# Zero fills of the row table issued by ScalarE instead of SyncE, in an attention and mixture-of-experts kernel

**Profiler page.** One profiled execution on the slowest core, in us unless ns is written; L12 is line 12 of the kernel. 1 busy time (PEld: TensorE's weight loads), 2 busy tenths in 40 slices (PEclk: granted clock), 3 DMA queues, 4 the chain that ended last, 5 costly groups with the idle time before them and its releaser, 6 DMA issues.

```text
span 1414.8 us, 18384 instructions; the slowest of 8 cores (1380.1 to 1414.8 us)
## 1 busy us (share of the span) xinstructions
PE 956.6 (68%) x5632; PEld 483.8 (34%) x5632; DVE 563.9 (40%) x1332; ACT 416.7 (29%) x833; POOL 261.7 (19%) x270
## 2 busy tenths in 40 slices
PE   2449999537064091799779999845987999898300
PEld 1114444213032040344334445422543554454100
DVE  2115565233041050555255555552432433333287
ACT  1023444314022040344344444411221222222143
POOL 8000000000000000000400000013543554343262
PEclk9679999869577596799989999966999999999755
DMA  9999999999999999722600000681267215415485
GB/s 149 164 167 155 115 115 133 136 138 136 137 143 133 139 132 158 251 84 84 230 30 31 31 30 17 193 283 30 66 241 238 71 51 201 135 56 194 166 252 194
DMA packets 63183, 191.35 MB, mean 135 GB/s; under 512 B 15214, under 2 KB 15470, under 8 KB 60528
## 3 DMA queue, kind: packets, MB, share of 16 engines
q0 software_dynamic: 39968, 125.39, 49.1%
q1 hardware_dynamic: 23120, 64.77, 14.6%
HBM read 342.95 MB, written 98.30 MB: 312 GB/s over the span
## 4 chain that ended last, share of the span: by engine, by line
PE 45%; another core or an unknown queue 18%; issue 8%; DMA 8%; DVE 7%; ACT 6%; DVEq 5%; ACTq 2%; POOL 1%; POOLq 0%
PE PA L385 16%; PE PA L485 5%; PE PC L659 4%; PE PD L660 4%; DMA WORK<-xr,idx 3%; PE T L348 3%; DMA BIG<-wk 2%; PE PA L635 2%; PE PA L637 2%; PE PB L635 2%; PE PB L637 2%; ACT WORK L735 2%; DMA BIG<-wit,widx 2%; ACTq L734 1%
## 5 line engine op out<-in xcount | busy, mean ns | idle before, releaser
L385 PE MATMUL PA<-BIG,WORK 128*128 128x512 bf16 x1536 | 373.3, 392 | 75.2 <-DVE WORK L913 31.4
L385 PEld LDWEIGHTS PA<-BIG,WORK 128*128 128x128 bf16 x1536 | 148.3, 101 | 252.5 <-issue 113.6
L468 PE MATMUL PB<-WORK 128*128 128x512 bf16 x64 | 25.7, 401 | 192.6 <-DVE BIG L936 192.6
L485 PE MATMUL PA<-BIG,WORK 128*128 128x512 bf16 x512 | 125.7, 389 | 9.2 <-issue 8.1
L659 PE MATMUL PC<-BIG,WORK 128*128 128x512 bf16 x312 | 121.6, 390 | 1.4 <-ACT WORK L832 1.4
L272 POOL DMA_DIRECT2D xptm<-x x1 | 0.6, 558 | 653.8 <-DMA xr<-xptm 653.8
L660 PE MATMUL PD<-BIG,WORK 128*128 128x512 bf16 x312 | 121.2, 389 | 0.0
L943 DVE SCALAR_TENSOR_TENSOR WORK<-PA,WORK 128x512 f32<-128x512 f32 x32 | 21.9, 683 | 209.2 <-DMA WORK<-x 192.4
L348 PE MATMUL T<-idbf_s,WORK 128*128 128x128 bf16 x880 | 70.3, 225 | 43.1 <-DMA WORK<-xr,idx 38.3
L828 ACT ACTIVATE WORK<-WORK 128x1024 bf16<-128x1024 f32 x39 | 41.2, 1057 | 165.4 <-DVE WORK L1170 165.4
L348 PEld LDWEIGHTS T<-idbf_s,WORK 128*128 128x128 bf16 x880 | 60.3, 101 | 70.5 <-issue 47.1
(11 more groups left out here) (196 smaller groups left out, 1576.6 us busy)
## 6 DMA issues: line engine op xcount, KB each, us to landing
xr<-xptm SPq DMA_DIRECT2D x16, 2048.0 KB, 54.4
wit<-win POOLq DMA_DIRECT2D x8, 2048.0 KB, 326.8
wot<-wout POOLq DMA_DIRECT2D x8, 2048.0 KB, 346.1
WORK<-x SPq DMA_DIRECT2D x16, 512.0 KB, 7.0
out<-BIG SPq DMA_DIRECT2D x16, 512.0 KB, 3.9
BIG<-wit SPq DMA_DIRECT2D x3, 2304.0 KB, 19.7
BIG<-wot SPq DMA_DIRECT2D x3, 2304.0 KB, 19.0
BIG<-wv POOLq DMA_DIRECT2D x1, 4096.0 KB, 57.3
```

Of the source, the lines that this page charges most:

```text
L385: i = e.matmul(dst, xfm[:, cs(c)], W[:, base + c * stride:base + c * stride + 512], start=(c == 0), stop=(c == 7))
L468: e.matmul(PB[:, 0:512], kd[:, h * 256:h * 256 + 128], v_[:, cs(h, 512)], start=True, stop=True)
L485: i = e.matmul(PAH[half], ogT[:, cs(cc)], W3[:, cc * 1024 + half * 512:cc * 1024 + half * 512 + 512], start=(cc == 0), stop=(cc == 15))
```

**Old kernel.**

| | us |
|---|---|
| time, median of 3 runs | 1427.86 |
| lowest and highest | 1415.40, 1439.14 |
| the profiled execution, its own time | 1416.33 |
| its span, slowest core (the cores: 1380.1 to 1414.8) | 1414.8 |
| TensorE busy with matmuls | 956.6 (68%) |
| VectorE busy | 563.9 (40%) |
| ScalarE busy | 416.7 (29%) |

**Reference program.**

```python
# x: (8, 2048, 1024) float32; per layer
q, k, v = x @ Wq, x @ Wk, x @ Wv           # 4 heads, DK = 256, DV = 512
gk = log_sigmoid(x @ Wgk + bgk) / 16
o  = chunk_simple_gla(q, k, v, gk)          # gated linear attention with a running state S
o  = o * rsqrt(mean(o * o) + EPS) * gnorm_w * silu(x @ Wg)
x  = layernorm(x + o @ Wo)
# mixture of experts: 8 experts, the best 2 of each token
probs = softmax(x @ router_w); top_p, top_e = top_k(probs, 2)
y  = gelu(x @ w_in[e] + b_in[e]) @ w_out[e] + b_out[e]     # for both experts of a token
x  = layernorm(x + sum(top_p * y))
```

**Modification.** The 16 fills leave SyncE's loop over x tiles (they stood after the loads of tiles 2 to 9) and are issued by ScalarE in tiles 0 to 7, two in each, between `softplus(t + 1)` and `rms(t, 1)`. Their source, destination, size and semaphore are the same.

```diff
 def sync_engine(e):
     ...
                 e.dma_start(out=xf, in_=x_h[cs(t), :]).then_inc(s["x_in"], 16)
-                if 2 <= t < 10:
-                    for a in (2 * (t - 2), 2 * (t - 2) + 1):
-                        e.dma_start(out=xr[a * 1024:(a + 1) * 1024, :].rearrange("(a p) c -> p a c", p=128),
-                                    in_=zero.unsqueeze(1).broadcast_to([128, 8, 1024])).then_inc(s["d_fill"], 16)
                 if t == NT - 2:
 def act_engine(e):
     ...
                 rms(t, 0)
                 if n < NT:
                     softplus(n)
+                if t < 8:
+                    for a in (2 * t, 2 * t + 1):
+                        e.dma_start(out=xr[a * 1024:(a + 1) * 1024, :].rearrange("(a p) c -> p a c", p=128),
+                                    in_=zero.unsqueeze(1).broadcast_to([128, 8, 1024])).then_inc(s["d_fill"], 16)
                 rms(t, 1)
                 if n < NT:
                     decays(n)
```

**Estimate beforehand.** The prediction took the DMA engines, and through them the x tiles, as the bound. Stalls of about 257 us against 192.4 us of removed wait gave 65 us, of which 45 were taken: 1428 + 45, about 1473 us, range 1420 to 1515.

**After the run.** Change in run time: +3.6%.

| | before | after |
|---|---|---|
| median, us | 1421.63 (4 runs) | 1471.10 (4 runs) |
| lowest and highest, us | 1412.61, 1439.14 | 1467.07, 1499.30 |
| profiled execution, its own time, us | 1416.33 | 1499.30 |
| span of core 5 in it, us | 1381.8 | 1455.1 |
| ratio | | 1.0364, 95% interval 1.0287 to 1.0441 |

The change makes the kernel slower by 3.6%. The profiled execution after was one of the slower ones that the chip shows now and then, here on cores 0 to 3, and the ratio leaves such executions out; so the rows of after are read from core 5, on the other, undisturbed die (cores 4 to 7), and stand beside core 5 of before.

The account below looks back on a forecast made before the run.

Parts of the forecast that it names:

- x gets its own queue, and the wait of 192.4 us goes: VectorE's wait for x tiles, 192.4 us in four tiles, is removed, as x gets SyncE's queue to itself.
- ScalarE is held, and VectorE and TensorE stop with it: Fills stand between two rms steps; while they hold ScalarE, no head is normalised, and VectorE and TensorE stop.
- The size of a hold, and where: Stalls from ScalarE's fills: 7 us in tile 0, near 44 in each of tiles 1 to 5, some 30 in tile 6.
- The 84 us: Time for a pair of fills under load, taken from about 94 us for two fills and an x tile.
- The discount from 65 to 45 us: Of 65 us net loss, 45 us taken: fewer stalls may be needed at the end if the queue holds more.
- the 1428 us of the forecast: Time of the kernel before the change, to which the forecast added 45 us.
- The way to the other side: ScalarE's queue takes pairs without holding it, the x wait vanishes: about 1236 us; faster by over 2% had chance 0.18.

**Why the prediction was right, and which terms were off.**

The prediction was 1473 us, range 1420 to 1515, slower; measured were 1471.10 us and a ratio of 1.0364 (1.0287 to 1.0441).

**The cause.** While GpSimd's table loads keep the DMA engines full, a pair of fills (4 MB) needs about 89 us to drain, and a free tile takes 40 us. The queue takes in about two fills (4.0 to 4.5 MB were left in it at the end of each long hold); beyond that the engine that issues is held. The change put ScalarE there: on core 5 it was held 263.6 us in its issues, where before VectorE had waited 191.8 us for x tiles behind the same fills. With ScalarE issuing the same pairs two tiles later it was held 206.0 us, and the kernel took 1423.43 us, the same as before (1.0009, interval 0.9965 to 1.0052). So the 50 us come from the pairs' standing in tiles 0 to 7 instead of 2 to 9: one more of them needs a long hold before the loads end. With the fills left on SyncE and only the x loads moved to ScalarE, both waits went and it took 1233.92 us; with ScalarE issuing one fill in a tile instead of two, from tile 0 on, it was held 36.9 us and the kernel took 1267.50 us. So neither the fills' sharing the DMA engines with the loads nor ScalarE as their issuer cost the time by itself; an engine on the critical path standing behind a full queue did.

**x gets its own queue, and the wait of 192.4 us goes.** Right. After the change VectorE has no wait for x at `res`, and x landed after 5.4 us (median) and 16.0 us (longest), where on core 0 the longest had been 81.7 us before. The Trainium skill, "DMA: Bandwidth & Descriptors", section "Queues, rings and completion order", says that SP and ACT each own one queue row with a ring on each of the same 16 DMA engines, and that an engine takes packets from the rows in turn. The trace agrees: 2100 packets of GpSimd's queue passed beside 2103 of the fill queue, and x went by them.

**ScalarE is held, and VectorE and TensorE stop with it.** Right. In the first long hold TensorE worked 7.44 us of 51, at a granted clock of 0.62, nearer to the level of 1.2 GHz (0.5) than to that of 2.4 GHz. The Trainium skill, "DMA: Bandwidth & Descriptors", section "Issuing engines are not separate DMA queues", says that issuing from several engines only saves the sequencer's time, which is "usually small relative to the DMA itself". Here a pair took the sequencer 1.00 us once the loads were over, but up to 53.8 us under load, of the 89 us in which the pair drained, and that decided the case.

**The size of a hold, and where.** Forecast were 7 us in tile 0, 44 us in each of tiles 1 to 5, 30 us in tile 6: 257 us. Measured on core 5 were 1.3, 10.4, then 51.5, 47.9, 53.8, 47.7 and 51.7 us: 264 us. The sum is right by terms that cancel. Tile 1 was put 34 us too high: from 103 to 142 us the queue drained 3.19 MB in 39 us (82 GB/s), against 47 GB/s later. GpSimd's packets were smaller then (4.35 MB in 1777, 2.4 KB each, against 7.09 MB in 2100, 3.4 KB), and with packets one for one the fills got a larger share. Tiles 2 to 5 were put 4 to 10 us too low: the pair took 89 us, not 84. The 84 us match the share of a pair by bytes in the 94 us that two fills and an x tile took; as the queues take turns by packets, the share goes by packets: 2080 for a pair (16640 for the 16 fills) beside 144 for an x tile make it 88 us, an estimate from the trace. Tile 6 was put 22 us too low, because the loads ended some 40 us later than before, where 20 us were forecast: the last packets of GpSimd's tables passed between 560 and 570 us before and between 600 and 610 us after (core 5), so the whole hold of tile 6, which ended at 597 us, fell under load.

**The discount from 65 to 45 us.** The stalls of 257 us, less the 192.4 us of waits for x, gave 65 us more; 20 of them were taken off for a queue that might hold more, and the forecast of 1473 us (1428 + 45) rests on that. The reason wasn't borne out: the queue held about two fills, no more than the stalls of the sum allow for, the holds exceeded the old waits by 71.8 us on core 5, the attention stage ended 66.4 us later, and the span of core 5 grew by 73.3 us. What made the smaller figure fit the metric is another thing. The time is that of the slowest core, which lies on cores 0 to 3 in both profiles. The median span of cores 0 to 3 was 1409.1 us in the profiled run of before and 1463.7 us in the run of after that took 1471.03 us, 55 us more; that of cores 4 to 7 was 1384.5 and 1454.1 us, 70 us more. Why the slower die lost less isn't settled. The median rose by 49.5 us, from 1421.63 us and not from the 1428 us of the forecast. So the forecast met the time to 2 us partly by luck: by a discount whose reason was wrong, and by a start 6 us too high. Without the discount it would have been 1493 us, slower too and within the range.

**The way to the other side.** It was said that, should ScalarE not be held, the time would be 1236 us. That condition didn't hold in the change. Where nobody on the path was held, with x on ScalarE and the fills on SyncE, the time was 1233.92 us. So the price put on the loss of that wait was right.

**What to carry to other kernels.**

Ask of every DMA issue what happens when its queue is full. Here the issuer was held, for up to 53.8 us a pair; so a bulk transfer belongs on an engine that nobody waits for, and a small, urgent load on the other queue. Here the exchange of the two (small loads on ScalarE, fills on SyncE) brought 13%, and the move of the fills to ScalarE lost 3.6%, although both give x a queue of its own. If a compute engine has to issue bulk transfers under load, give it no more in a tile than the queue drains in a tile: one fill a tile instead of two made 1267.50 us out of 1471.10.

**What the runs showed of the hardware.**

- Beside a busy queue of GpSimd, the queue with the fills passed the same number of packets, whether SyncE issued them with x in the queue (4002 to 4003), ScalarE (2100 to 2103) or SyncE with x moved out (3879 to 3878), so its bandwidth depended on the other queue's packet size: 82 GB/s beside packets of 2.4 KB, 47 GB/s beside packets of 3.4 KB.
- A third queue with little in it didn't slow the fill queue visibly, when x went by ScalarE's queue and the fills by SyncE's: 587 packets of x beside 3878 of fills from 246 to 410 us, with 7.83 MB of fills where the shared queue had passed 8.53 MB of fills and x before.
- The queue of ScalarE took in about two fills of 2 MB before ScalarE was held: at the ends of the six holds of 10 to 54 us, 4.05 to 4.48 MB had been issued and not yet passed. With one fill in a tile of 40 us, nine were taken in about 0.4 us each, with 3.86 MB left at the end of the ninth issue. Whether the limit is one of bytes or of packets was not tested; all fills had the same size.
